# Splitting the eight-block token statistics around the state update in a GNN + mixture-of-experts kernel

**Profile.** How to read it: one execution, slowest core, us unless ns; L and a number is a source line. 1 busy time by engine, 2 the same in 40 slices (tenths; PEclk the granted TensorE clock), 3 DMA queues, 4 the chain that set the end, 5 groups by cost and what they waited for, 6 DMA issues and landing times. The chain is left out here.

```text
span 862.3 us, 12669 instructions
## 1 busy us (share of the span) xinstructions
PE 801.4 (93%) x3711; PEld 652.4 (76%) x3711; DVE 662.1 (77%) x1392; ACT 467.6 (54%) x722; POOL 290.1 (34%) x293
## 2 busy tenths in 40 slices
PE   4899999999999999999999999999999978787883
PEld 2688888888878888887888888888888866665662
DVE  5778767778987767888776778866666666899897
ACT  2444444487344445863444468544444327988872
POOL 5217000006880000078600001840000033788886
PEclk9999999999999999999999999999999968999997
DMA  9922222222622223125222231221001028565433
GB/s 307 332 93 74 79 91 84 93 92 68 207 67 91 78 98 115 50 84 182 91 71 105 91 102 50 91 68 37 18 18 36 1 73 230 144 180 143 122 88 95
DMA packets 73376, 89.29 MB, mean 104 GB/s; under 512 B 4405, under 2 KB 57095, under 8 KB 73351
## 3 DMA queue, kind: packets, MB, share of 16 engines
q1 hardware_dynamic: 68870, 76.51, 27.9%
q0 software_dynamic: 2880, 10.49, 4.1%
q10 hardware_dynamic: 1600, 2.00, 0.6%
HBM read 74.44 MB, written 14.55 MB: 103 GB/s over the span
## 5 line engine op out<-in xcount | busy, mean ns | idle before, releaser
L454 PE MATMUL ps_agg<-a_mat,nat_hi 128*128 128x512 f32 x640 | 252.3, 394 | 0.4 <-DVE nat_lo L729 0.4
L454 PE MATMUL ps_agg<-a_mat,nat_lo 128*128 128x512 f32 x640 | 250.2, 391 | 0.0
L454 PEld LDWEIGHTS ps_agg<-a_mat,nat_hi 128*128 128x128 f32 x640 | 120.9, 189 | 26.6 <-DVE nat_lo L729 1.2
L454 PEld LDWEIGHTS ps_agg<-a_mat,nat_lo 128*128 128x128 f32 x640 | 120.9, 189 | 25.2
L635 ACT ACTIVATE hT_hi<-hT 128x512 fp32r<-128x512 f32 x64 | 40.5, 633 | 140.2 <-DVE hT L760 140.2
L718 DVE SCALAR_TENSOR_TENSOR cand<-ps_hn,bias_hh,cand 128x512 f32<-128x512 f32 x80 | 59.9, 749 | 72.6 <-ACT cand L604 72.0
L391 POOL DMA_DIRECT2D x_dram<-xbuf x6 | 5.7, 944 | 315.0 <-DVE xbuf L684 315.0
L604 ACT ACTIVATE cand<-ps_r,bias_rz 128x512 f32<-128x512 f32 x80 | 55.1, 688 | 80.3 <-PE ps_r L472 79.4
L620 ACT ACTIVATE cand<-cand,bias_ih 128x512 f32<-128x512 f32 x80 | 58.0, 725 | 57.9 <-DVE cand L721 57.9
L768 DVE TENSOR_TENSOR hT_lo<-hT,hT_hi 128x512 fp32r<-128x512 f32 x64 | 48.2, 753 | 43.8 <-ACT hT_hi L635 43.8
L472 PE MATMUL ps_z<-hT_hi,w_hhT 128*128 128x512 f32 x160 | 69.6, 435 | 0.0
(11 more groups left out here) (204 smaller groups left out, 1755.1 us busy)
## 6 DMA issues: line engine op xcount, KB each, us to landing
a_raw<-in_adj_dram SPq DMA_DIRECT2D x52, 512.0 KB, 3.4
w_cur<-wc_dram SPq DMA_DIRECT2D x38, 384.0 KB, 3.7
a_next<-in_adj_dram SPq DMA_DIRECT2D x12, 512.0 KB, 7.0
xn<-in_x_dram SPq DMA_DIRECT2D x8, 512.0 KB, 4.4
xbuf<-in_x_dram POOLq DMA_DIRECT2D x8, 512.0 KB, 4.5
z_in<-z_dram SPq DMA_DIRECT2D x8, 512.0 KB, 4.3
w_raw<-in_L_ffn_W_dram SPq DMA_DIRECT2D x32, 128.0 KB, 2.3
z_res<-z_dram SPq DMA_DIRECT2D x8, 512.0 KB, 4.7
```

The costliest lines, as they stand in the source:

```text
L454: mm = nc.tensor.matmul(ps_agg[h][:], part[lane][:, k, :], a_mat[lane][:, k, half(h)], start=(k == 0 and part is nat_hi), stop=(k == KB - ...
```

**Timings so far.**

| what | us |
|---|---|
| median of three runs | 863.59 |
| the profiled execution's own time | 865.1 |
| its span in the profile | 862.3 |
| PE busy | 801.4 (93%) |
| DVE busy | 662.1 (77%) |
| ACT busy | 467.6 (54%) |
| POOL busy | 290.1 (34%) |
| PE busy in 70 to 194 us, of 124 | 124.00 |
| PE busy in 235 to 245 us, of 10 | 8.49 |
| PE busy in 402 to 412 us, of 10 | 8.50 |

**Reference program.**

```python
def _layernorm(x, axis=-1, eps=1e-05):
    m = jnp.mean(x, axis=axis, keepdims=True)
    v = jnp.var(x, axis=axis, keepdims=True)
    return (x - m) / jnp.sqrt(v + eps)

def gnn(h, adj):                      # 5 layers, weights w_ih, w_hh shared
    A = (adj != 0)
    for l in range(5):
        m = h @ weight[l]
        agg = einsum('bij,bid->bjd', A, m)
        gi, gh = agg @ w_ih.T + b_ih, h @ w_hh.T + b_hh
        r, z = sigmoid(gi_r + gh_r), sigmoid(gi_z + gh_z)
        n = tanh(gi_n + r * gh_n)
        h = (1 - z) * n + z * h
    return h

x = x + gnn(_layernorm(x), adj)
x = x + ffn(_layernorm(x))            # top-2 experts, not touched by the change
```

**Patch.**

`token_stats` with eight blocks makes eight `bn_stats`, then eight `bn_aggr`, all in front of the state update. In the four kinds of slots that hold such statistics they are now made by two helpers. Four `bn_stats` are in front of the update. The other four and the eight `bn_aggr` are behind it, in front of `hT_lo`. The statistics over four blocks in the last pair (`half_stats`) and those of the second phase stay as they were.

```diff
+        def first_stats(dve, src, stat6, done_sem, done_count):
+            dve.wait_ge(done_sem, done_count)
+            for k in range(HK):
+                nc.vector.bn_stats(stat6[:, k, :], src[:, k, :])
+
+        def other_stats(dve, src, stat6, mv, step_sem, step, done_sem):
+            for k in range(HK, KB):
+                ins = nc.vector.bn_stats(stat6[:, k, :], src[:, k, :])
+            ins.then_inc(step_sem, 1)
+            dve.wait_ge(step_sem, step)
+            detach(dve)
+            for k in range(KB):
+                ins = nc.vector.bn_aggr(mv[:, k, :], stat6[:, k, :])
+            ins.then_inc(done_sem, 1)
...
+                        stats = None
                         if edge == "" and isinstance(l, int) and not last:
                             dve.wait_ge(xn_loaded[h], 16 * p + 16)
-                            token_stats(dve, KB, xn[h], stat6, mv1[h], stats_step, 4 * p + 3 + h, stats_done)
+                            stats = (xn[h], mv1[h], 4 * p + 3 + h)
                         if edge == "tail" and q == 3 and not last:
                             dve.wait_ge(x1_done, 4 * p + 2)
-                            token_stats(dve, KB, xbuf[0], stat6, mv2[0], stats_step, 4 * p + 5, stats_done)
+                            stats = (xbuf[0], mv2[0], 4 * p + 5)
                         if edge == "head" and q == 1 and not at_start:
...
-                            token_stats(dve, KB, xbuf[1], stat6, mv2[1], stats_step, 4 * p + 2, stats_done)
+                            stats = (xbuf[1], mv2[1], 4 * p + 2)
+                        if stats is not None:
+                            first_stats(dve, stats[0], stat6, stats_done, stats[2] - 1)
 
                         dve.wait_ge(n_act, s + 1)
...
+                        if stats is not None:
+                            other_stats(dve, stats[0], stat6, stats[1], stats_step, stats[2], stats_done)
```

**Estimate beforehand.** TensorE was taken to bound the graph layers, with 3.0 us at most to win in two waits; allowing for z_fold's possible cost elsewhere, 2.4 us was taken off, giving 861.2 us, range 860.0 to 863.5.

**Outcome.** About level: a run takes 0.38% less time than it did.

The kernel with the change took 860.86 us (median of six runs, 860.39 to 861.2), the kernel before 863.72 us (median of six runs). The medians differ by 2.9 us. The ratio is 0.9962, with a 95% interval of 0.9952 to 0.9972: 3.3 us of 863.7, with an interval of 2.4 to 4.1 us.

The account below looks back on a forecast made before the run.

Parts of the forecast that it names:

- its two holes: First pair, second new batch's statistics slots: TensorE's transposes wait 1.32 us for the state, then 0.2 us on nat_lo.
- the most to be had: Graph layers, first pair: both TensorE waits together were put at 3.0 us, the upper limit of the gain.
- half of the statistics and the aggregation: Ahead of the update: four bn_stats (0.82 us), a 0.15 us gap and bn_aggr (0.64 us) go, 1.6 us in all.
- a hole of about 0.5 us in each pair: After the filled gaps, nat_lo comes at about 241.9 us, wanted at about 241.4, unless VectorE's earlier delay goes too.
- `z_fold` and `hT_lo` would part: Ahead of the slot: z_fold comes about 2 us later and hT_lo earlier, ending the clash behind hT_lo's 2.62 us.
- a few tenths elsewhere: The later z_fold meets other two-operand VectorE work and may cost a few tenths of a us there.
- The way to a slower kernel: Moved z_fold stretches updates; nat_lo 1 to 2 us late in three pairs; about 865.5 us; slower by over 0.3%: chance 0.08.

**Why the prediction was right, and which terms were off.**

The main cause first. The kernel went from 863.72 to 860.86 us (the ratio of the runs is 0.9962, 0.38% faster, with an interval of 0.28 to 0.48%) because two stretches in which TensorE stood waiting, 2.0 us each, closed almost entirely. Each had two conditions together: VectorE came into the slot 1.9 us late, since one `hT_lo` (two operands in SBUF) had clashed with a GpSimd add and took 2.62 us instead of 0.69; and in that slot all eight blocks' statistics stood in front of the state update. The change removed both: that `hT_lo` took 0.68 us, as GpSimd's add (`z_fold`) waits for statistics that now come later and began at 231.92 us instead of 229.54, and only four blocks' statistics are in front of the update. The runs show the first condition is the one that matters most. With the adds on GpSimd left out and VectorE's order untouched, the kernel took 861.62 us where the one before took 865.27 on that chip, and both waits were gone. With only the statistics two slots earlier split, it took 861.0 us on the same chip, again with eight `bn_stats` in front of the update in the slot of the wait. With the split only in that slot itself, it took 862.77 us, and TensorE waited 0.6 us for `nat_lo` instead. The times of these three are too close to rank them; by the traces the first two won 4.0 us over the two holes and the last 2.2.

Point by point:

- That TensorE bounds the graph layers and that only its two holes can be won was right: its products' waits in the layers up to 660 us, 1.3 and 0.2 us, each twice, are gone. The weight loads that waited 0.6 us for `nat_lo` at each hole wait 0.4 and 0.3 us.
- That the two holes are worth 3.0 us, "the most to be had", was the mis-sized term. It took the waits at face value. From the starts of the transposes (9.65 and 8.72 us for slots that otherwise take 8.19) each was worth 2.0 us, and three of the runs won 4.0. The list counts a wait from the recorded end of the product before it, 0.39 us behind its start, while undisturbed products start 0.23 us apart: at the wait for `nat_lo`, listed as 0.18 us, two starts were 0.57 us apart, the next followed after 0.34, and the slot lost 0.53 us.
- That half of the statistics and the aggregation (1.6 us) taken from in front of the update bring the state 0.3 us ahead of TensorE's need was right as far as it goes. With the split in that slot alone, the state ended at 237.62 us and the transposes began at 238.04 without a wait, 0.4 us of slack.
- That `nat_lo` would then open a hole of about 0.5 us in each pair, unless VectorE also lost its delay, was right in mechanism: with the split in that slot alone the listed wait was 0.63 and 0.60 us, and it cost 0.9 us of TensorE's time each (slots of 9.12 and 9.08 us instead of 8.19).
- That `z_fold` and `hT_lo` would part was right, and it was the larger part of the gain, which the prediction treated as the condition for keeping it. `z_fold` moved 2.8 us back, where 2 were forecast.
- That the moved `z_fold` would cost a few tenths elsewhere was right: about 0.2 us at each hole, where `diff` took 1.57 and `gate_z` 1.04 us and `nat_lo` came late by it, and 0.3 us behind the third pair, 0.6 to 0.7 in sum. The forecast took 0.6 off its 3.0. So the gain of 2.4 us that it summed up is short by the 1.0 us that the holes were worth more: the trace shows 3.4. The difference of the medians, 2.9 us, lies between, and the interval of 2.4 to 4.1 us holds both. That the predicted 861.2 us came within 0.4 us of the median is in part luck.
- The way to a slower kernel, stretched updates and a late `nat_lo` in slots without slack, is visible in small: those 0.3 us behind the third pair, through `hT_lo` and the PSUM tile it reads rather than through `nat_lo`, and the 0.2 us at each hole through `nat_lo`.

A VectorE instruction with two SBUF inputs was held until about the end of a GpSimd add of two tensors: `hT_lo` took 2.62 us and ended 0.57 us after the add. The Trainium skill (SBUF — State Buffer, section "SBUF: two separate sides") says that the two engines share one pair of ports under an exclusive lock, that a VectorE instruction with two SBUF inputs needs it against a GpSimd instruction that reads SBUF, and that whichever starts first holds it while the other blocks. The blocking agrees with the trace. The recorded order does not always: `hT_lo` started at 228.80 us and `z_fold` at 229.54, and the one recorded as first was held up; undisturbed it would have ended at 229.49, before the add's recorded start. A GpSimd span is rough, so which of the two held the ports first is not shown. The same pair in the other order (`z_fold` at 231.92, `diff` at 232.21) ended alike.

What stays open: whether the split in the slots other than the first new batch, or in those other than the finished second lane, costs anything that a timing resolves. The traces put the whole change 0.6 us behind the split in either of these slots alone, and the intervals overlap. The split of the finished first lane alone was not tried; that it moved the `z_fold` that stretches the update behind the third pair is read from the traces.

**What to carry to other kernels.**

When the engine that bounds the kernel waits for another now and then, look upstream for the one instruction of that other engine that took several times its median: here the page's mean of 753 ns hid 2 of 64 at 2.6 us, and removing the clash was worth more (4.0 us by the trace) than removing work in the slot of the wait (2.2 us). Moving work in one queue also moves another engine's work that waits for its result, so ask which two-operand instructions will then stand side by side. And price a hole by the distance between starts of the same instruction in a disturbed and an undisturbed slot, not by the wait listed.

**What the runs showed of the hardware.**

A VectorE operation on two SBUF tensors (`hT_lo`, `diff`, `gate_z`) ended 0.53 to 0.57 us after the end of an overlapping GpSimd add of `z_fold`: 231.42 after 230.85, 233.78 after 233.22, 234.93 after 234.40. GpSimd gave time too: in the kernel after, the second and third of its three adds took 1.09 and 0.68 us beside these instructions, where they take 0.75 and 0.46 in slots without such an overlap. And it can be GpSimd that waits. In the kernel before, a `diff` recorded 0.02 us ahead of an add kept its 0.69 us, and the add took 1.27 instead of 0.75:

```profile
566.94 0.69 DVE L755 TENSOR_TENSOR diff<-hT,cand 128x512 f32<-128x512 f32 x1 [0.19 <-ACT cand L620]
566.96 1.27 POOL L399 TENSOR_TENSOR z_fold<-z_fold 128x256 f32<-128x256 f32 x1
```

Over the traces, five VectorE instructions were recorded ahead of an add with GpSimd idle, and all five kept their time. Five others were held although recorded ahead of the add, `hT_lo` at 228.80 us among them, and each of them began while GpSimd's DMA issue in front of the add was under way. That is what the traces have in common; no run tests it.

Beside GpSimd's `tensor_scalar` on `z_nat` or `xn`, `gate_z` took 0.76 us and `hT` 0.83 instead of 0.69, while `diff` and `hT_lo` mostly kept 0.66 to 0.70; the `tensor_scalar` took 0.87 us, often 1.3, instead of 0.79. So both were slowed and neither was held for the whole of the other. The Trainium skill (SBUF — State Buffer, section "Who interferes with whom") says that a VectorE instruction with two SBUF inputs contends with a GpSimd instruction that reads SBUF, that the lock is exclusive, and that issue order and not the shape of the operation decides who blocks. For `tensor_scalar` the VectorE times differ from that, and the measurement decides: at 239.47 us `hT_lo` began 0.10 us behind a `tensor_scalar` and kept 0.69 us, and the `tensor_scalar` took 1.30.

A DMA issue on GpSimd with no add behind it did not slow `hT_lo` (0.69 us). VectorE instructions with one operand in PSUM (`agg_lo`, `nat_lo`, 0.68 us) and `bn_stats` (four in 0.86 us) ran beside GpSimd's adds at their usual time.
